# One exponential for two score tiles in a causal attention kernel

### Which function is being tuned?

```python
Q, K, V = (_split_heads(x @ W.T, 16) for W in (WQ, WK, WV))
scores = jnp.einsum('bhqd,bhkd->bhqk', Q, K) / jnp.sqrt(jnp.float32(dk))
scores = jnp.where(causal, scores, NEG)
m = jnp.max(scores, axis=-1, keepdims=True)
e = jnp.exp(scores - m)
attn = e / jnp.sum(e, axis=-1, keepdims=True)
out = jnp.einsum('bhqk,bhkd->bhqd', attn, V)
...
x = _layernorm(x + out @ WO.T)
x_q = activation_quant(simple_rms_norm(x))
x = _layernorm(x + x_q @ w_deq.T + bias)
```

### What does the change do?

Two neighbouring key tiles that both lie below the diagonal share one activation over 2048 columns. The even tile issues none; the odd tile's reads both halves of the score buffer and writes two quarters of `PT`, and both tiles are marked done by it. Diagonal tiles keep their own. There are 192 such pairs: for `qc` of 1, 2 and 3, each head pair has 2, 4 and 6 of them, and 8 head pairs and 2 sequences follow. The scores' wait for the exponential of tile `u - 2` stays in the code as it was.

```diff
+                        if colo == 0 and k % 2 == 0 and k + 1 <= 4 * qc - 1:
+                            expv[u] = None
+                        elif colo == 0 and k % 2 == 1 and k <= 4 * qc - 1:
+                            W("s", "t", stv)
+                            assert pt % 2 == 1 and p == 1
+                            def f2(eng, pt0=pt - 1):
                                 eng.activation(
-                                    PT[:, pt * 1024:(pt + 1) * 1024],
-                                    psall[:, p * 1024:(p + 1) * 1024],
+                                    PT[:, pt0 * 1024:(pt0 + 2) * 1024],
+                                    psall[:, 0:2048],
                                     AF.Exp, bias=ebias[:, :],
                                     scale=0.125).then_inc(sem_s, 1)
+                            emit("s", f2)
+                            expv[u] = bump("s")
+                            expv[u - 1] = expv[u]
+                        else:
+                            W("s", "t", stv)
...
```

More of the change, by code:

```diff
@@ L469, in ph2 @@
                                 n_started += len(mms)
-                        W("s", "t", stv)
                         colo = max(0, k - 4 * qc) * 128
-                        def f2(eng, p=p, pt=pt, colo=colo):
-                            if colo == 0:
+                        if colo == 0 and k % 2 == 0 and k + 1 <= 4 * qc - 1:
[4 more added lines that the diff above has]
+                            def f2(eng, pt0=pt - 1):
@@ L488, in ph2, with f2 @@
-                        emit("s", f2)
-                        expv[u] = bump("s")
+                            emit("s", f2)
[3 more added lines that the diff above has]
+                            W("s", "t", stv)
+                            def f2(eng, p=p, pt=pt, colo=colo):
+                                if colo == 0:
+                                    eng.activation(
+                                        PT[:, pt * 1024:(pt + 1) * 1024],
+                                        psall[:, p * 1024:(p + 1) * 1024],
+                                        AF.Exp, bias=ebias[:, :],
+                                        scale=0.125).then_inc(sem_s, 1)
+                                else:
+                                    w_ = 512 - colo
+                                    src = ap(psall, p * 1024 + colo,
+                                             (4096, 128), (512, 2), (1, w_))
+                                    dst = ap(PT, pt * 1024 + colo,
+                                             (4096, 128), (512, 2), (1, w_))
+                                    eng.activation(
+                                        dst, src, AF.Exp, bias=ebias[:, :],
+                                        scale=0.125).then_inc(sem_s, 1)
+                            emit("s", f2)
+                            expv[u] = bump("s")
```

### What did one profiled run look like?

One profiled execution on the slowest core, in us unless ns is written; L12 is line 12 of the kernel. 1 busy time (PEld: TensorE's weight loads), 2 busy tenths in 40 slices (PEclk: granted clock), 3 DMA queues, 4 the chain that ended last, 5 costly groups with the idle time before them and its releaser, 6 DMA issues.

```text
span 1816.2 us, 24434 instructions; the slowest of 8 cores (1798.1 to 1816.2 us)
## 1 busy us (share of the span) xinstructions
PE 1241.0 (68%) x8710; PEld 593.9 (33%) x8710; DVE 511.7 (28%) x1373; ACT 878.9 (48%) x1172; POOL 293.1 (16%) x567
## 2 busy tenths in 40 slices
PE   0999877777777754656209987778777777456562
PEld 0444333343444322223104443334434343222221
DVE  1001332211111265656300013322111113566562
ACT  0332126787888434353303322167878783443433
POOL 1000222222121102111100002222221211111211
PEclk9999776577787777787659998755777787778786
DMA  9233003000000012111092320030000000121211
GB/s 161 47 47 47 1 1 47 1 1 1 1 2 1 1 47 73 66 70 70 27 165 40 47 47 1 1 48 1 1 1 1 2 1 3 45 93 47 72 44 46
DMA packets 21398, 64.47 MB, mean 35 GB/s; under 512 B 803, under 2 KB 803, under 8 KB 21284
## 3 DMA queue, kind: packets, MB, share of 16 engines
q0 software_dynamic: 16928, 46.14, 12.8%
q1 hardware_dynamic: 4356, 16.78, 2.8%
HBM read 75.50 MB, written 16.78 MB: 51 GB/s over the span
## 4 chain that ended last, share of the span: by engine, by line
PE 40%; ACT 26%; POOL 9%; issue 9%; DVE 7%; DMA 5%; ACTq 2%; DVEq 2%; POOLq 0%
ACT PT L474 18%; PE psall L268 12%; POOL PT L498 9%; PE psall L804 8%; PE psall L313 8%; DMA wslotA<-wqt 5%; PE psall L374 4%; PE psall L392 3%; ACT x L736 2%; ACT x1b L741 2%; ACTq L878 2%; ACT qT L785 2%; PE psall L771 2%; PE psall L418 2%; ACT outst L879 1%
## 5 line engine op out<-in xcount | busy, mean ns | idle before, releaser
L474 ACT ACTIVATE PT<-psall,ebias 128x1024 bf16<-128x1024 f32 x448 | 468.5, 1116 | 307.8 <-PE psall L374 307.8
L374 PE MATMUL psall<-QT,KT 64*128 64x512 bf16 (+3 forms) x1280 | 282.5, 452 | 124.8 <-ACT PT L474 110.9
L392 PE MATMUL psall<-Vx,PT 128*128 128x65 bf16 x4352 | 304.2, 216 | 85.1 <-POOL PT L498 83.4
L498 POOL TENSOR_TENSOR PT<-PT,mask 128x128 bf16<-128x128 bf16 x512 | 200.6, 425 | 703.4 <-ACT PT L474 703.0
L392 PEld LDWEIGHTS psall<-Vx,PT 128*128 128x128 bf16 x4352 | 211.3, 110 | 248.2 <-issue 237.3
L535 DVE RECIPROCAL rinv<-psall 128x4 f32<-128x4 f32 x64 | 11.7, 183 | 635.9 <-PE psall L392 635.9
L268 PE MATMUL psall<-xT,wslotA 128*128 128x512 bf16 x512 | 115.1, 389 | 94.4 <-DMA wslotA<-wqt 94.4
L804 PE MATMUL psall<-wslotB,qT 128*128 128x512 bf16 x512 | 146.2, 456 | 36.8 <-ACT qT L785 36.8
L326 DVE CAST Vx<-psall 128x512 bf16<-128x512 f32 x64 | 44.3, 692 | 386.4 <-PE psall L313 386.4
L616 PE MATMUL psall<-wslotA,OT 128*128 128x512 bf16 x512 | 123.6, 404 | 36.9 <-DVEq L836 34.7
L313 PE MATMUL psall<-wslotA,xT 128*128 128x512 bf16 x512 | 147.4, 458 | 0.0
(11 more groups left out here) (111 smaller groups left out, 834.8 us busy)
## 6 DMA issues: line engine op xcount, KB each, us to landing
xstg<-x SPq DMA_DIRECT2D x16, 1024.0 KB, 4.9
y<-outst POOLq DMA_DIRECT2D x16, 1024.0 KB, 4.3
xT<-xt POOLq DMA_DIRECT2D x8, 1024.0 KB, 22.4
wslotA<-wqt POOLq DMA_DIRECT2D x2, 2048.0 KB, 43.0
wslotB<-wkt POOLq DMA_DIRECT2D x2, 2048.0 KB, 54.0
wslotA<-wvt POOLq DMA_DIRECT2D x2, 2048.0 KB, 16.6
wslotB<-w8t POOLq DMA_DIRECT2D x2, 2048.0 KB, 16.5
wslotA<-wot POOLq DMA_DIRECT2D x2, 2048.0 KB, 17.4
```

Of the source, the lines that this page charges most:

```text
L374: last = eng.matmul(out, lhsT, rhs, start=True, stop=True, skip_group_check=True)
L392: last = eng.matmul(out, lhsT, rhs, start=(i_glob < 2), stop=(i_glob >= n_total - 2), skip_group_check=True)
L474: eng.activation(PT[:, pt * 1024:(pt + 1) * 1024], psall[:, p * 1024:(p + 1) * 1024], AF.Exp, bias=ebias[:, :], scale=0.125).then_inc(sem_ ...
L498: last = eng.tensor_tensor(blk, blk, mask01[:, :], ALU.mult)
```

### How fast was the old version?

| what | value |
|---|---|
| time, median of 2 runs | 1813.46 us (1811.46 to 1815.45) |
| profiled execution: its time, its span | 1817.78 us, 1816.2 us |
| TensorE matmul busy | 1241.0 us (68%) |
| ScalarE busy | 878.9 us (48%) |
| VectorE busy | 511.7 us (28%) |
| exponentials of 1024 columns (L474) | 448, 468.5 us busy, 1116 ns each |
| scores matmuls (L374) | 1280, 282.5 us busy |
| PV matmuls (L392) | 4352, 304.2 us busy |
| chain that ended last: TensorE, ScalarE | 40%, 26% |
| granted TensorE clock, 525 to 534 us | 0.50 |
| granted TensorE clock, 535 to 539 us | 1.00 |

### What was expected?

ScalarE's exponentials were taken to set attention's pace; merging loses their overlap with TensorE. Head-pair terms summed to +310 us, 2120 at the low clock, or 2023 at the full clock; forecast 2105 us, range 2030 to 2150.

### Did it help?

Change in run time: +18.1%.

The change makes the kernel slower: 2145.43 us (median of 11 runs) against 1818.35 us (median of 10 runs of the kernel before, on the same chips), a ratio of 1.181 with a 95% interval of 1.1759 to 1.186. That is 327 us more. In some executions of most kernels here the cores of one die had a lower granted clock and took some per cent longer; those are left out of all ratios and of all times of the experiments. The forecast was 2105 us, in a range of 2030 to 2150.

The account below looks back on a forecast made before the run.

Parts of the forecast that it names:

- The overlap of the two engines goes for all 192 pairs of tiles: Causal attention: the merged activation waits for the second score tile, and no further score matmul starts before it ends.
- The merged activation takes 1.97 us: ScalarE, per merged pair: 1116 ns for 1024 columns plus 856 ns for the further ones at 0.84 ns each.
- The merge saves about 0.2 us a pair: ScalarE: 1.97 us merged in place of 2.19, twice the cold cadence; claimed as all there is to gain.
- The path of an inner pair, 3.9 us: Activation 1.97 us plus 1.93: hand-over 0.14, scores 0.54, PV 0.56, scores 0.54, last matmul's end and hand-over back 0.15.
- The sum over all head pairs, +310 us: Attention: +2.7, +6.5 and +10.2 us for 2, 4 and 6 pairs, 16 head pairs of each, giving 2120 us.
- the wait before the first diagonal activation: Each head pair was claimed to pay 0.76 us before its first diagonal activation.
- the first merged activation came about 0.4 us later: Each head pair was claimed to pay about 0.5 us before its first activation, for the second score tile.
- The clock stays mostly low: TensorE in attention: low clock mostly, as each pair has a gap of over a microsecond; 2120 us at low clock.
- the hedge against it: Case of TensorE keeping its full clock, scores at 0.39 us and PV about as long: about +210 us.
- The forecast's time for the full clock, 2023 us: Whole kernel if TensorE kept its full clock: about +210 us, 2023 us.
- The rival that only ScalarE's saving counts, 1786 us: Score tiles and PV hide in existing waits; saving 192 x 0.14 = 27 us; faster 0.01, within 2% 0.02.

### Why was the prediction right?

The main cause of the 327 us is that merging two exponentials took away the double buffering between TensorE and ScalarE. The score buffer has two halves. Before, one was filled while the other was read. The merged activation reads both, so it starts only when the second tile is written, and no half is free until it ends. Two tiles took 2.0 to 2.1 us before and 3.92 after. It is shown by the runs that put parts of the change back alone. With both waits kept but two narrow activations in place of the wide one, the kernel took 2174.70 us, no less than the 2145.43 with the wide one. With only the late start kept it took about 1993 us, with only the late release kept about 2010, and with neither 1818.

Point by point:

- *The overlap of the two engines goes for all 192 pairs of tiles*: right. ScalarE stands idle 1.95 us before each inner merged activation (one that follows another of its head pair) at the low clock, where it had run thirteen activations without a gap, and TensorE 1.66 us before the scores that follow.
- *The merged activation takes 1.97 us*, from the slope between activations of 256 and 1024 columns: right to the digit, 1967 ns measured for 2048 columns. The Trainium skill, "ScalarE: Activation LUTs", section "What ACT_TABLE_LOAD costs", gives 280 ns and 0.833 ns per column with a pointer as bias, 1986 ns here; the trace agrees within 1%. The same section says that neighbours overlap by about 93 ns, and here starts lie 1.02 us apart at 1.11 us each.
- *The merge saves about 0.2 us a pair*, as the difference to two tiles at the low-clock cadence of 2.19 us: a little too much. Two narrow activations in a row measured 0.16 us more per pair than the merged one, close to the 0.14 that the forecast used in its rival. That makes about 30 us in all; the run with two narrow activations was 29 us slower.
- *The path of an inner pair, 3.9 us*: right, measured 3.92, with no term off by more than 0.02 us. That the first PV lies on it, because TensorE runs in order, was shown: with both PV groups moved behind both score tiles the kernel took 2050.10 us, 95 less.
- *The sum over all head pairs, +310 us*: a little small; it measured 329. Per head pair of chunks 1, 2 and 3 the forecast was +2.7, +6.5 and +10.2 us, measured +3.0, +6.9 and +10.7. The term that was off is the kernel before: two of its full tiles had been put at up to 2.19 us, and ran at 2.0 to 2.1. With 2.0 throughout, the forecast's own terms give +3.1, +6.9 and +10.7. Two smaller errors cancel: the wait before the first diagonal activation was 0.85 us and not 0.76, and the first merged activation came about 0.4 us later and not 0.5 (idle time 3.41 us, before about 3.0).
- *The clock stays mostly low*: right, and the hedge against it was not needed. The sum gave 2120 us, and 2023 if TensorE kept its full clock; the forecast of 2105 lies between. These 15 us, the 19 of the sum and a start from 1813 us, where ten executions of the kernel before gave 1818, make up the 40 us by which it was too low. So the measured time lies near the upper end of the range. From the second head pair of chunk 1 on the granted clock was 0.50, that is 1.2 GHz, in every window read, while before it was 0.80 in the last chunk. TensorE was busy 119.50 of 200 us there with a gap in every pair; before, 95.25 of 127. The Trainium skill, "TensorE: Matmul & The Clock Gate", section "A second HAM failure mode: psum-queue depth-cycling", tells of a kernel that idles briefly between groups of matmuls so often that its clock keeps changing. The trace agrees that the gaps go with a loss of clock, for with matmuls put into them it rose to 1.00, but not on the form: here it does not swing, it stays low.
- *How much of the loss is clock*: with useless matmuls in TensorE's idle time, which brought both kernels to a granted clock of 1.00 in most of the last chunk, they took 2036 and 1800 us. So 236 us are the price of waiting when TensorE runs fast, against 327 as they are: some 90 us, a good quarter, come from the low clock. By the head pairs of the last chunk it is 3.4 of 10.7 us, nearly a third. The forecast's time for the full clock, 2023 us, was 13 us below the 2036.
- *The rival that only ScalarE's saving counts, 1786 us*: refuted. ScalarE's busy time did fall, by 14 us, and its idle time grew by far more.

What stays open: the added matmuls are not a pure change of clock, since they also occupy TensorE, and the changed kernel with them spread over 30 us between executions; its two shortest, 2027 and 2028 us, would make the split 228 to 99. The prices of the two waits, 175 and 193 us, were measured with the clock low and not parted from it. Merging with a second pair of halves was not tried: it would need all 4096 columns of `psall`, and the upper half of them holds the PV sums, V's projection and the transposes.

### What carries over to other kernels?

Before merging two instructions to save a fixed cost, ask which buffers the merged one holds and for how long. Merging over both halves of a double buffer turns two overlapping engines into two that take turns: here 0.16 us was saved per pair, and the pair still took 1.9 us more. Both ends count: a late start and a late release each cost about 1 us per inner pair, and the price can be written down beforehand from durations in the trace. Where taking turns can't be avoided, put only what the other engine waits for ahead of the hand-over: moving PV behind the scores won back 95 us.

### What did the runs show of the hardware?

- An activation over 2048 columns of PSUM takes 1967 ns, on the same line as narrower ones (474 ns at 256, 1116 at 1024): reading both halves at once costs nothing extra that these runs show.
- In the changed kernel the granted clock fell to its lower level and stayed there over some 200 us of attention, with TensorE busy 119.50 of 200 us and a 1.66 us gap in each 3.92 us. With the late start alone it was also 0.50, with TensorE busy 36.52 of 50 us and a 0.81 us gap in each 3.07 us. Five matmuls of 512 columns per pair, 1.24 us of work with no use, and two ahead of each of the last PV groups brought it to 1.00 in the last chunk and made the changed kernel about 110 us faster.
- In the kernel before, the same trick at the start and the end of the head pairs gave about 15 us (1800 against 1815).
